# Down projection of a fused attention and feed-forward kernel: four output buffers, spread evictions, last-chunk reads issued ahead

## The diff under test

Residual and output buffers go from three to four each; the residuals take the whole 8 KB that held two of each, and the outputs go to `a_b` and to the freed weight tile `wmt`. An eviction is no longer put into the instruction streams where its last matmul is, but into a list `late`, from which one is taken at each step, and in the first chunk at every third step. The residuals of the last chunk get buffers of their own, and all eight are issued after the last stored chunk. The stored sums of four tiles are fetched at once, where two were; the buffers of a tile are two halves of 1024 columns, the third pair lies over the row of scales, whose last 256 columns are copied out first, and the fourth over the four output buffers. Tiles 4 to 6 are fetched when tiles 0 to 2 have been written out, tile 7 when the matmuls of tile 3 are done (before, tiles 2 and 3 waited for the writing of 0 and 1, and 4 to 7 for the matmuls of tile 3).

```diff
@@ -138,7 +138,8 @@
               *[f"xr{i}" for i in range(3)], *[f"hs{i}" for i in range(3)],
               *[f"f1{i}" for i in range(4)], *[f"ug{i}" for i in range(3)],
               *[f"b1{i}" for i in range(4)], *[f"wd{i}" for i in range(6)], "wrow",
-              *[f"hr{i}" for i in range(3)], *[f"h2s{i}" for i in range(3)],
+              *[f"hr{i}" for i in range(4)], *[f"h2s{i}" for i in range(4)],
+              *[f"hq{i}" for i in range(NT)],
               *[f"fe{i}" for i in range(NT)], *[f"o{i}" for i in range(NT)])
 
         AR = e(nc.sbuf_tensor("AR", [128, ARENA // 2], BF16))
@@ -166,6 +167,7 @@
         rcp = sb("rcp", 4)
         mv2, r2, nmr2 = sb("mv2", NT * 2), sb("r2", NT), sb("nmr2", NT)
         wmt = sb("wmt", KC * 128, BF16)
+        wr4 = sb("wr4", CH_W[4])
         bqc, bkc = sb("bqc", H), sb("bkc", G)
         suug, sudp = sb("suug", KC), sb("sudp", IC)
         wsup, wsgt = sb("wsup", IC), sb("wsgt", IC)
@@ -790,21 +792,23 @@
         wrow = vf(O_WROW, E)
         p.w(sy, ffn_pe)
         wrow_tok = p.inc(sy.dma_start(wrow, ws_dp[:, :]), "wrow", 16)
-        hr = [vf(O_HR, HT), vf(O_HR + 2 * K1, HT), a_b[:, 0:HT]]
-        h2 = [vf(O_H2, HT), vf(O_H2 + 2 * K1, HT), a_b[:, HT:T]]
+        wmf = wmt[:, :].bitcast(F32)
+        hr = [vf(O_UN + i * 2 * K1, HT) for i in range(4)]
+        hr4 = [vf(O_UN + t * K1, CH_W[4]) for t in range(NT)]
+        h2 = [a_b[:, 0:HT], a_b[:, HT:T], wmf[:, 0:HT], wmf[:, HT:T]]
         outs = [(c, t) for c in range(5) for t in range(NT)]
-        hr_tok, hr_free, h2_free = [None] * len(outs), [None] * 3, [[], [], []]
+        hr_tok, hr_free, h2_free = [None] * len(outs), [None] * 4, [[], [], [], []]
         acc_free = list(free)
 
         def hr_load(k):
             c, t = outs[k]
-            p.w(sy, *(end_ffn if k < 3 else []), hr_free[k % 3],
+            dst, name = (hr[k % 4][:, 0:CH_W[c]], f"hr{k % 4}") if c < 4 else (hr4[t], f"hq{t}")
+            p.w(sy, *(end_ffn if k < 4 else []), hr_free[k % 4 if c < 4 else t // 2],
                 *[(f"hs{i}", p.n[f"hs{i}"]) for i in range(3)])
-            hr_tok[k] = p.inc(sy.dma_start(
-                hr[k % 3][:, 0:CH_W[c]], scr_h1[t][:, CH_E[c]:CH_E[c] + CH_W[c]]),
-                f"hr{k % 3}", 16)
-
-        for k in range(3):
+            hr_tok[k] = p.inc(sy.dma_start(dst, scr_h1[t][:, CH_E[c]:CH_E[c] + CH_W[c]]),
+                              name, 16)
+
+        for k in range(4):
             hr_load(k)
 
         def bts(hf, j, lo=0, hi=HT):
@@ -865,34 +869,35 @@
             w = CH_W[c]
             bk, lo = acc_of(c, t)
             p.w(dv, tok, wrow_tok)
-            t_ = p.inc(dv.tensor_tensor(dst, bank(bk, lo, lo + w), wrow[:, CH_E[c]:CH_E[c] + w],
-                                        ALU.mult), "dv")
+            row = wrow[:, CH_E[c]:CH_E[c] + w] if c < 4 else wr4[:, :]
+            t_ = p.inc(dv.tensor_tensor(dst, bank(bk, lo, lo + w), row, ALU.mult), "dv")
             acc_free[bk] = t_
             p.w(dv, t_, hr_tok[k])
-            t_ = p.inc(dv.scalar_tensor_tensor(dst, hr[k % 3][:, 0:w], a_col[:, t:t + 1], dst,
+            res = hr[k % 4][:, 0:w] if c < 4 else hr4[t]
+            t_ = p.inc(dv.scalar_tensor_tensor(dst, res, a_col[:, t:t + 1], dst,
                                                ALU.mult, ALU.add), "dv")
-            hr_free[k % 3] = t_
-            if k + 3 < len(outs):
-                hr_load(k + 3)
+            if c < 4:
+                hr_free[k % 4] = t_
+            if k + 4 < 4 * NT:
+                hr_load(k + 4)
             return t_
 
         def down_out(k, tok):
             c, t = outs[k]
-            dst = h2[k % 3][:, 0:CH_W[c]]
-            p.w(dv, *h2_free[k % 3])
+            dst = h2[k % 4][:, 0:CH_W[c]]
+            p.w(dv, *h2_free[k % 4])
             t_ = h2_make(k, dst, tok)
             p.w(sy, t_)
             st = p.inc(sy.dma_start(scr_h2[t][:, CH_E[c]:CH_E[c] + CH_W[c]], dst),
-                       f"h2s{k % 3}", 16)
-            h2_free[k % 3] = [st, h2_stats(t, c, dst, t_)]
+                       f"h2s{k % 4}", 16)
+            h2_free[k % 4] = [st, h2_stats(t, c, dst, t_)]
 
         LAG2, SKEW = 3, 16
         ev = [[None] * IC, [None] * IC]
-        pieces_loaded = 6
+        late = deque()
 
         def group(c, g, f):
 
-            nonlocal pieces_loaded
             if c == 0:
                 p.w(pe, ev[g][f])
             for t in range(4 * g, 4 * g + 4):
@@ -900,7 +905,7 @@
                 if f == IC - 1 and (c > 0 or t % 2):
                     ptok = p.inc(inst, "pe")
                     for t_ in ((t,), (t - 1, t))[c == 0]:
-                        down_out(NT * c + t_, ptok)
+                        late.append((NT * c + t_, ptok))
             k, _ = wd_part(c, f)
             if g == 1 and (f + 1) * CH_W[c] % 4096 == 0:
                 wd_free[k] = ptok if f == IC - 1 else p.inc(inst, "pe")
@@ -918,24 +923,35 @@
                     f = i - lag - SKEW * g
                     if 0 <= f < IC:
                         group(c, g, f)
-
-
-        stores = [(f"h2s{i}", p.n[f"h2s{i}"]) for i in range(3)]
-        fb = [vf(O_WD[2], E), vf(O_WD[3], E), vf(O_WD[2], E), vf(O_WD[3], E),
-              *[vf(i * 8 * K1, E) for i in range(4)]]
+                if late and (c > 0 or i % 3 == 0):
+                    down_out(*late.popleft())
+        while late:
+            down_out(*late.popleft())
+
+
+        for t in range(NT):
+            hr_load(4 * NT + t)
+        stores = [(f"h2s{i}", p.n[f"h2s{i}"]) for i in range(4)]
+
+
+        fb = [(vf(o_, T), vf(o_ + 4 * K1, T)) for o_ in (O_WD[2], O_WD[3], O_WROW)] + \
+            [(a_b[:, :], wmf)]
+        fb += [fb[0], fb[1], fb[2], (vf(0, T), vf(4 * K1, T))]
         fe_tok, o_tok2 = [None] * NT, [None] * NT
-        fb_ready = [wd_free[26], wd_free[27]] + [None] * 6
         W3 = CH_E[4]
 
-        def fetch(t):
-            p.w(sy, fb_ready[t], *stores)
-            fe_tok[t] = p.inc(sy.dma_start(fb[t][:, 0:W3], scr_h2[t][:, 0:W3]), f"fe{t}", 16)
-
-        def final(t, tok):
-            F = fb[t]
-            p.w(dv, fb_ready[t])
-            h2t = h2_make(NT * 4 + t, F[:, W3:E], tok)
-            s_ = h2_stats(t, 4, F[:, W3:E], h2t)
+        def fetch(t, *ready):
+            p.w(sy, *ready, *stores)
+            p.inc(sy.dma_start(fb[t][0], scr_h2[t][:, 0:T]), f"fe{t}", 16)
+            fe_tok[t] = p.inc(sy.dma_start(fb[t][1][:, 0:W3 - T], scr_h2[t][:, T:W3]),
+                              f"fe{t}", 16)
+
+        def final(t, tok, *ready):
+            lo_, hi_ = fb[t]
+            new = hi_[:, W3 - T:]
+            p.w(dv, *ready)
+            h2t = h2_make(NT * 4 + t, new, tok)
+            s_ = h2_stats(t, 4, new, h2t)
             p.w(dv, s_)
             o_ = t * st_pieces * 6
             t_ = p.inc(dv.bn_aggr(mv2[:, 2 * t:2 * t + 2], stat[:, o_:o_ + st_pieces * 6]), "dv")
@@ -947,31 +963,35 @@
             p.w(dv, r_)
             n_ = p.inc(dv.scalar_tensor_tensor(nmr2[:, t:t + 1], mv2[:, 2 * t:2 * t + 1], -1.0,
                                                r2[:, t:t + 1], ALU.mult, ALU.mult), "dv")
-            p.w(ac, n_, fe_tok[t], h2t)
-            lo = p.inc(ac.activation(F[:, 0:896], F[:, 0:896], AF.Identity,
-                                     bias=nmr2[:, t:t + 1], scale=r2[:, t:t + 1]), "ac")
+            p.w(ac, n_, fe_tok[t])
+            lo = p.inc(ac.activation(lo_, lo_, AF.Identity, bias=nmr2[:, t:t + 1],
+                                     scale=r2[:, t:t + 1]), "ac")
             p.w(dv, n_, fe_tok[t])
-            hi = p.inc(dv.tensor_scalar(F[:, 896:E], F[:, 896:E], r2[:, t:t + 1],
-                                        nmr2[:, t:t + 1], ALU.mult, ALU.add), "dv")
+            hi = p.inc(dv.tensor_scalar(hi_, hi_, r2[:, t:t + 1], nmr2[:, t:t + 1], ALU.mult,
+                                        ALU.add), "dv")
             p.w(sy, hi)
-            p.inc(sy.dma_start(out[t][:, 896:E], F[:, 896:E]), f"o{t}", 16)
+            p.inc(sy.dma_start(out[t][:, T:E], hi_), f"o{t}", 16)
             p.w(sy, lo)
-            o_tok2[t] = p.inc(sy.dma_start(out[t][:, 0:896], F[:, 0:896]), f"o{t}", 16)
-
-        fetch(0)
-        fetch(1)
+            o_tok2[t] = p.inc(sy.dma_start(out[t][:, 0:T], lo_), f"o{t}", 16)
+
+        p.w(dv, wrow_tok)
+        row_end = p.inc(dv.tensor_copy(wr4[:, :], wrow[:, W3:E]), "dv")
+        p.w(dv, row_end)
+        ready = [wd_free[26], wd_free[27], row_end, None, None, None, None, None]
+        for t in range(4):
+            fetch(t, ready[t])
         for t in range(NT):
             for f in range(IC):
                 inst = down_mm(4, t, f)
             tok = p.inc(inst, "pe")
             if t == 3:
-                for q in range(4, NT):
-                    fb_ready[q] = tok
-                    fetch(q)
-            final(t, tok)
-            if t + 2 < 4:
-                fb_ready[t + 2] = o_tok2[t]
-                fetch(t + 2)
+                fetch(7, tok)
```

(6 more changed lines are left out.)

## The computation

```python
x = _layernorm(x + attn(x))                       # x: [2, 4096, 2048]
def ffn(x):                                       # INTER = 8192, SCALE = 64
    x = fwht(x * SU_ug) / SCALE
    x_up   = x @ W_up.T   * (Wscale_ug[:INTER] * SCALE)
    x_gate = x @ W_gate.T * (Wscale_ug[INTER:] * SCALE)
    x = silu(x_gate) * x_up
    x = fwht(x * SU_dp) / SCALE
    return x @ W_down.T * (Wscale_dp * SCALE)
x = _layernorm(x + ffn(x))
```

## Where the time went without the edit

| | us |
|---|---|
| time, median of 3 (lowest 2139.48, highest 2435.18) | 2141.48 |
| profiled execution, its own time | 2136.54 |
| profiled execution, span of the slowest core | 2135.4 |
| spans of the 8 cores | 2124.1 to 2135.4 |
| PE busy in that span | 2031.7 (95%) |
| DVE busy | 583.2 (27%) |
| ACT busy | 488.2 (23%) |

### Its profile

How to read it: one execution, slowest core, us unless ns; L and a number is a source line. 1 busy time by engine, 2 the same in 40 slices (tenths; PEclk the granted TensorE clock), 3 DMA queues, 4 the chain that set the end, 5 groups by cost and what they waited for, 6 DMA issues and landing times.

```text
span 2135.4 us, 30182 instructions; the slowest of 8 cores (2124.1 to 2135.4 us)
## 1 busy us (share of the span) xinstructions
PE 2031.7 (95%) x11760; PEld 1045.6 (49%) x11760; DVE 583.2 (27%) x1461; ACT 488.2 (23%) x639; POOL 115.2 (5%) x220
## 2 busy tenths in 40 slices
PE   6999999999997999999999999999999899898996
PEld 2444466666664444444444444444446544343465
DVE  0111155444565422222222222222224411203033
ACT  0111277777874110101010101010103300000002
POOL 3000000000000000000000000000000000000000
PEclk9999999999998999999999999999999999999998
DMA  9894122222323344444554445445538344646458
GB/s 150 136 147 71 40 68 74 70 72 71 71 61 74 68 89 96 96 94 85 96 97 93 85 97 97 93 84 96 98 69 156 65 87 76 141 79 139 79 147 272
DMA packets 92171, 206.99 MB, mean 97 GB/s; under 512 B 11648, under 2 KB 51584, under 8 KB 87040
## 3 DMA queue, kind: packets, MB, share of 16 engines
q0 software_dynamic: 33024, 134.40, 36.0%
q1 hardware_dynamic: 59008, 70.66, 11.7%
HBM read 294.31 MB, written 24.12 MB: 149 GB/s over the span
## 4 chain that ended last, share of the span: by engine, by line
PE 83%; DMA 8%; DVE 4%; issue 2%; ACT 2%; POOL 1%; SPq 0%; DVEq 0%; ACTq 0%; POOLq 0%
PE PS L179 83%; DMA scr_h<-AR 3%; DMA AR<-xkv 2%; ACT AR L435 1%; DMA AR<-AR 1%; DMA a_b<-scr_h 1%; DVE AR L479 1%; DMA out<-AR 1%; POOL AR L217 1%; DVE AR L872 0%; DVE AR L868 0%; DVE AR L369 0%; DVE stat L859 0%; DMA AR<-scr_h 0%; DVE rcp L472 0%
## 5 line engine op out<-in xcount | busy, mean ns | idle before, releaser
L179 PE MATMUL PS<-AR 128*128 128x512 bf16 (+3 forms) x11296 | 1988.3, 334 | 63.6 <-DMA AR<-WkT 19.3
L179 PEld LDWEIGHTS PS<-AR 128*128 128x128 bf16 x11296 | 1006.9, 98 | 1021.2 <-issue 115.6
L435 ACT ACTIVATE AR<-PS,negc 128x1024 bf16<-128x1024 f32 (+7 forms) x384 | 323.1, 866 | 123.1 <-PE PS L179 114.1
L771 ACT ACTIVATE AR<-PS,sgate 128x512 bf16<-128x512 f32 x128 | 88.1, 688 | 825.4 <-PE PS L179 825.4
L775 DVE SCALAR_TENSOR_TENSOR AR<-PS,scombo,AR 128x512 bf16<-128x512 f32 x128 | 96.1, 751 | 445.5 <-ACT AR L771 445.5
L726 DVE CAST AR<-PS 128x512 bf16<-128x512 f32 x128 | 88.6, 692 | 270.8 <-PE PS L179 270.8
L943 ACT ACT_TABLE_LOAD x1 | 1.3, 1283 | 362.3 <-DVE mv L941 362.3
L631 POOL DMA_DIRECT2D AR<-WupT x64 | 33.9, 530 | 911.1 <-PE PS L179 911.1
L449 DVE TENSOR_TENSOR AR<-AR,maskb 128x128 bf16<-128x128 bf16 x256 | 51.7, 202 | 109.7 <-ACT AR L435 109.6
L274 DVE TENSOR_TENSOR AR<-PS,AR 128x512 bf16<-128x512 f32 x32 | 21.9, 691 | 217.7 <-PE PS L179 217.7
L868 DVE TENSOR_TENSOR AR<-PS,AR 128x512 f32<-128x512 f32 (+1 forms) x30 | 16.8, 559 | 209.6 <-PE PS L179 164.1
(11 more groups left out here) (62 smaller groups left out, 318.8 us busy)
## 6 DMA issues: line engine op xcount, KB each, us to landing
AR<-WupT POOLq DMA_DIRECT2D x64, 512.0 KB, 5.1
AR<-WgateT POOLq DMA_DIRECT2D x64, 512.0 KB, 8.9
AR<-WdownP POOLq DMA_DIRECT2D x32, 1024.0 KB, 8.4
AR<-AR SPq DMA_DIRECT2D x256, 64.0 KB, 5.0
AR<-xkv POOLq DMA_DIRECT2D x6, 2048.0 KB, 22.6
scr_h<-AR SPq DMA_DIRECT2D x48, 256.0 KB, 3.0
AR<-WqT POOLq DMA_DIRECT2D x16, 512.0 KB, 5.8
AR<-xtok SPq DMA_DIRECT2D x16, 512.0 KB, 3.9
```

Source lines behind the costliest of these rows:

```text
L179: return pe.matmul(o, lhsT, rhs, start=start, stop=stop, skip_group_check=True)
L435: et = p.inc(ac.activation(ebuf[:, :, cs:], sps[:, :, cs:], AF.Exp, bias=negc[:, 0:1], scale=INV_SQRT_D), "ac")
L771: at = p.inc(ac.activation(gsl[k], bank(2 + k), AF.Silu, bias=0.0, scale=sgate[:, c:c + 1]), "ac")
```

## On the chip

Run time went down by 0.75%.

| | before | after |
|---|---|---|
| median of all runs, us | 2140.48 | 2123.58 |
| range of the undisturbed runs, us | 2138.13 to 2141.48 | 2121.14 to 2125.62 |
| span of the slowest core in the profiled execution, us | 2135.4 | 2120.1 |
| spans of the 8 cores, us | 2124.1 to 2135.4 | 2104.2 to 2120.1 |

The ratio of the times is 0.9925, 95% interval 0.9911 to 0.9939: 13 to 19 us faster. It leaves out executions such as the one of 2435.18 us, in which the cores of a die were granted a lower clock. The forecast was 2111 us (2098 to 2128): direction and range held, the gain was a little over half of the 30 us forecast.

The account below looks back on a forecast made before the run. The down projection was taken as bound by TensorE, so only its waits and the tail could be won: 11 + 12 + 7 = 30 us, 1.4%, so 2111 us, 2098 to 2128 in 8 cases of 10.

Parts of the forecast that it names:

- the first chunk: Down projection's first chunk: TensorE's 10.2 us wait for VectorE's cast goes with a fourth buffer and spaced evictions, about 11 us.
- The borders of the 512-wide chunks: Chunk borders two and three: waits for evicted banks and slower clock cost about 9 us each, 18 together; 12 won.
- The tail: Behind the last matmul: with residuals and sums there early, VectorE follows TensorE at once; 7 of 18 us won.
- the bytes would set the end: Behind the last matmul: the same bytes must be fetched and written, so transfers may set the end; only 7 us taken.
- The way to a slower kernel: Last chunk: reads issued together delay sums, TensorE stalls; 35 us lost against 25 won, 2151 us; slower by over 2% 0.03.
- the case that the borders keep all their waits: Chunk borders two and three: their waits stay and nothing is won there; 2123 us.

## Looking back

### Why the gain came, and why it was a little over half of the forecast

**The main cause of the gain is the first chunk.** There TensorE no longer stands 10 us behind a cast that VectorE, working in order, had to leave until a store gave an output buffer back. The wait was 9.6 to 11.3 us on the eight cores and is 0.6 or 0.7. Before, on core 1:

```profile
1700.49 0.42 DVE L868 TENSOR_TENSOR AR<-PS,AR 128x256 f32<-128x256 f32 x1 [6.23 <-DMA scr_h<-AR]
...
1702.02 1.27 DVE L822 CAST AR<-PS 128x512 bf16<-128x512 f32 x2
...
1702.84 1.01 PE L179 MATMUL PS<-AR 128*128 128x256 bf16 x4 [10.22 <-DVE AR L822]
```

The fourth eviction (1700.49) waits for a store, the cast comes behind it, and TensorE behind the cast. The prediction gave this 11 us, and that was right: from the down projection's first matmul to the first eviction of 512 columns, which the first chunk's wait delays and those of the borders do not, it took 194.2 us on average before and 182.4 after, 11.8 less. With the fourth buffer but the evictions of the first chunk back at their old places, not spaced three steps apart, the wait was 3.9 us on every core and that stretch 187.4 us, so the buffer gives 7 of the 12 us and the spacing 5. The prediction counted on both and did not say their shares; what the spacing gives without the buffer was not run.

**The borders of the 512-wide chunks: mis-sized.** The prediction took 12 of 18 us. What was there to win was sized well: from the first eviction of 512 columns to the last matmul it took 310.4 us on core 1, the slowest before, and 292.1 on every core when the weight loads were left out and no border wait was left, so 18.3 us. The change won 8.4 us there on average, but unevenly: five cores kept 3 to 10 us of waits, three no more than 1.1, and the metric is the slowest core. On core 4, the slowest after the change, the waits fell only from 12.6 to 10.2 us and this stretch was 305.7 us: 4.7 less than on core 1 before, 5.3 less than on core 4 itself.

The reason is the one that the prediction named and priced too low: the second group's evictions wait for the first group's stores. The fourth buffer sends a fourth store off at once, but does not make a store faster. On core 4 a store issued at 1802.24 us holds its buffer until 1831.11, and TensorE waits:

```profile
1802.24 1.19 SPq L891 DMA_DIRECT2D scr_h<-a_b  x1
...
1831.11 0.69 DVE L873 TENSOR_TENSOR a_b<-PS,AR 128x512 f32<-128x512 f32 x1 [13.19 <-DMA scr_h<-a_b]
...
1831.95 0.58 PE L181 MATMUL PS<-AR 128*128 128x512 bf16 x1 [4.02 <-DVE a_b L873]
```

Why a store of 256 KB takes so long was shown by leaving transfers out. Without the weight loads it landed in 4 us on that core and no core waited. Without the residual reads it landed in 11 us beside the weights, and again no core waited. So the stores are slow because three weight pieces are loaded beside them at a border, and because residual reads stand in their own queue. The Trainium skill says in "DMA: Bandwidth & Descriptors", section "Queues, rings and completion order", that each engine takes the queues it has work for in turn, packet by packet; the traces show a store slowed by the weights in another queue, 11 us for 4 with no residual read beside it, but not the taking of turns. A fourth buffer was thus a weak lever here: what took the waits away was fewer bytes at the border. Whether the same bytes at another time, or a fifth buffer, would do it too was not tried.

**The tail: the step that failed.** The prediction took 7 of 18 us for the time behind the last matmul, since residuals and stored sums would be there early. The tail did not move: 17.1 us on average before, 17.7 after (18.1 on the slowest core before, 16.6 on the slowest after). On core 4 VectorE waited for no residual but the first tile's, yet it waited 5.42 us for the sums of tile 6, until 2105.5 us, after the last matmul, and finished outputs had piled up. What the prediction overlooked is the order of SyncE's own stream. The fetch for tile 4 stands behind the outputs of tile 0 and ahead of those of tile 1, and waits until tile 0 has been written out; so tile 1, done at 2071.3 us, was issued at 2078.2, and tile 3, done at 2079.7, at 2099.2. The fetches behind it came late with it, that of tile 6 at 2097.0. SyncE's waits for outputs grew from 15.6 to 21.2 us on the eight cores to 31.1 to 34.9. With nothing changed but the three fetches of tiles 4 to 6 put behind the outputs of tile 3, the waits fell to 4.1 to 9.4 us, the tail to 11.3 us on average, and the kernel took 2115.85 and 2118.05 us, against 2121.14 to 2125.62. The prediction feared that the bytes would set the end; in the kernel as changed it was the order, and the bytes are what the kernel so reordered seems to come up against, with its transfer engines busy at 0.91 to 0.96 in the last 40 us of matmuls on its slowest core; that was not tested.

**The way to a slower kernel did not come.** It had the reads issued together at the start of the last chunk delay the first tiles, so that VectorE held banks and TensorE stalled, 2151 us. On no core did TensorE wait for a bank in the last chunk.

The sum, on average over the cores: 11.8 us from the first chunk and 8.4 from the borders, less 0.6 from the tail, less 2.2 because the stage began later in the profiled execution, is 17.4 us. From the slowest core before (core 1) to the slowest after (core 4), which is what the metric compares, it is 12.0, 4.7 and 1.5, less 2.9, or 15.3 us. The forecast had 11, 12, 7 and 0: the first term held, and the other two gave 6 us of 19. The forecast also named 2123 us for the case that the borders keep all their waits; that 2123.58 was measured is chance, for that case counted on 7 us from the tail.

### What to carry to other kernels

When a fetch has to wait for a buffer, put it in the issuing queue behind every output that is ready earlier, for SyncE's stream held back everything behind such a wait here, a finished output by 19.5 us, and with three such fetches in place of two its waits for outputs went from 15.6 to 21.2 us up to 31.1 to 34.9. A buffer more took away most of the wait of the first chunk but not those of the borders, where stores of 256 KB took 17 to 26 us; where a store is slow for the transfers that run beside it, look at what is in flight in that stretch before adding buffers. With a metric of the slowest core, read the border on several cores: the mean gain here was larger than the gain of the core that counts, 17.4 us to 15.3.

### What the runs showed of the hardware

The time to landing of the same 256 KB store ran from 3.8 to 26.1 us on one core, depending on what ran beside it: about 4 us without the weight pieces, which the profile lists under another queue, 11 with them alone, 17 to 26 with residual reads in the store's own queue as well (medians at the first border of 512-wide chunks). Before, on the same core, the stores of that border had medians of 15 to 27 us.

In the profiled execution of the changed kernel the cores 0, 2, 4 and 6 took 2116.7 to 2120.1 us and 1, 3, 5 and 7 took 2104.2 to 2107.5; with the fetches put behind the outputs of tile 3 it was the odd ones that were later. Most of the gap arose in the down projection, 486.6 us on average for the first set and 476.8 for the second; 4.1 us were there when it began. Without the weight loads, or without the residual reads, no border wait was left and it took 473.9 to 478.1 us on all cores, so within this stage the two sets part at the borders. Why one core of a pair lands its stores sooner was not tried. The Trainium skill, "HBM Reference", section "Specifications (TRN2)", says that the two cores of a pair share the bandwidth of their memory; no run here separates that from a difference in when the two reach a border.
